# The attention's value sums cut into three bursts inside the unit, and ScalarE's rounds made a loop

### What does this kernel compute?

```python
def _L1_attn_ref(x, Wq, Wk, Wv, Wo):          # 16 heads of 8, T = 512
    q = (x @ Wq.T).reshape(B, T, H, Dh).transpose(0, 2, 1, 3)
    k = (x @ Wk.T).reshape(B, T, H, Dh).transpose(0, 2, 1, 3)
    v = (x @ Wv.T).reshape(B, T, H, Dh).transpose(0, 2, 1, 3)
    logits = jnp.einsum('bhqd,bhkd->bhqk', q, k) * scale
    logits = jnp.where(causal_mask, neg, logits)
    attn = _softmax(logits, axis=-1)
    out = jnp.einsum('bhqk,bhkd->bhqd', attn, v)
    out = out.transpose(0, 2, 1, 3).reshape(B, T, D)
    return out @ Wo.T
```

### What does the change do?

ScalarE's batches 1 to 5 of the attention, unrolled before, become a hardware loop, each round beginning with a one-column exponential (`warm`). On TensorE the sums of key tiles 1, 3 and 2 of the unit before now stand in two places, after chunk 1 and after chunk 2, and key tile 0 of the unit itself stands after its own chunk 7. The waits for the copied-out bank go with key tile 0. The two other edits keep the count of the dummy instructions and the last sums in step.

```diff
-                    warm(act, s, i + (BODIES if layer else 1), ACT.Gelu)
+                    warm(act, s, i + (BODIES + B - 2 if layer else 1), ACT.Gelu)
...
-            for b in range(1, B - 2):
+            with act.Fori(1, B - 2) as b:
+                warm(act, s, b + (BODIES - 1), ACT.Exp)
                 body(b, False, False, True)
+            warm(act, s, B - 2 + (BODIES - 1), ACT.Exp)
             body(B - 2, False, False, False)
...
-                    weights(n, gg, 1, 3, first)
-                    if gg == 3:
-                        pe.wait_ge(q["o_ready"], 2 * b + 1)
-                    elif gg == 1 and not first:
-                        pe.wait_ge(q["o_ready"], 2 * b)
+                    weights(n, gg, 1, 2, first)
                     if before:
-                        for kt in (0, 1, 3, 2):
-                            sums(*last_unit, kt, first)
+                        sums(*last_unit, 1, first)
+                    weights(n, gg, 2, 3, first)
+                    if before:
+                        sums(*last_unit, 3, first)
+                        sums(*last_unit, 2, first)
                     weights(n, gg, 3, 4, first)
...
-                    weights(n, gg, 7, 9, first)
+                    weights(n, gg, 7, 8, first)
+                    if gg == 2:
+                        pe.wait_ge(q["o_ready"], 2 * b + 1)
+                    elif gg == 0 and before:
+                        pe.wait_ge(q["o_ready"], 2 * b)
+                    sums(n, gg, b, 0, first)
+                    weights(n, gg, 8, 9, first)
...
-            for kt in (0, 1, 3, 2):
+            for kt in (1, 3, 2):
                 sums(G * B - 1, G - 1, B - 1, kt, False)
```

### Where does the old version spend its time?

The page is one execution under the profiler, slowest core; times in us unless marked ns, Lnnn a source line. Parts: engine busy times, 40 slices in busy tenths (PEclk is TensorE's granted clock), DMA queues, the critical chain, the costliest instruction groups (busy, mean ns, idle before and its releaser), DMA issues. The chain is left out here.

```text
span 933.6 us, 18387 instructions
## 1 busy us (share of the span) xinstructions
PE 784.0 (84%) x5585; PEld 601.8 (64%) x5585; DVE 598.0 (64%) x1378; ACT 518.4 (56%) x1098; POOL 424.2 (45%) x527
## 2 busy tenths in 40 slices
PE   2898833999759889999999999996557999999993
PEld 2566623988625546666666666654536999999773
DVE  5478844557649977778787777742740666678365
ACT  3466547666515566666676676664332665655541
POOL 2655467727468413242433332224367730472274
PEclk9999965999879989999999999997579999999997
DMA  5940013546354221313131322100013332342222
GB/s 143 366 130 1 18 45 98 164 127 163 85 175 125 69 87 46 106 34 101 34 110 42 102 67 69 35 1 1 13 41 98 96 103 67 92 117 62 83 68 65
DMA packets 82156, 80.45 MB, mean 86 GB/s; under 512 B 9856, under 2 KB 61758, under 8 KB 82110
## 3 DMA queue, kind: packets, MB, share of 16 engines
q1 hardware_dynamic: 73122, 62.68, 22.1%
q0 software_dynamic: 8192, 16.79, 6.3%
q10 hardware_dynamic: 796, 0.42, 0.2%
HBM read 41.06 MB, written 38.80 MB: 86 GB/s over the span
## 5 line engine op out<-in xcount | busy, mean ns | idle before, releaser
L1678 ACT ACTIVATE Pb<-ps,low 128x512 f32<-128x512 f32 x320 | 212.2, 688 | 135.3 <-PE ps L1775 91.1
L1556 DVE TENSOR_REDUCE m<-ps 128x4 f32<-128x1024 f32 x128 | 156.0, 1221 | 69.7 <-PE ps L1752 50.4
L935 POOL DMA_INDIRECT YG<-yslots,slot x128 | 130.4, 1019 | 134.6 <-issue 69.9
L1775 PE MATMUL ps<-Q,KZ 128*128 128x128 f32 (+3 forms) x512 | 161.3, 393 | 6.7 <-ACT Pb L1678 6.0
L392 POOL DMA_INDIRECT xslots<-XN,slot x128 | 125.6, 981 | 69.2 <-issue 37.6
L1487 POOL TENSOR_SCALAR_AFFINE_SELECT Pb<-Pb 128x512 f32<-128x512 f32 (+1 forms) x84 | 67.8, 807 | 177.1 <-ACT Pb L1678 176.6
L1341 PE MATMUL ps<-wdn,hb 128*128 128x128 f32 x960 | 133.8, 276 | 6.1 <-ACT hb L1160 5.7
L1163 ACT ACTIVATE hb<-ps,upb 128x128 f32<-128x128 f32 x320 | 91.5, 369 | 66.4 <-PE ps L1329 66.3
L1752 PE MATMUL ps<-KZ,Q 128*128 128x512 f32 x320 | 113.8, 434 | 14.3 <-DMA KZ<-terms 9.1
L1341 PEld LDWEIGHTS ps<-wdn,hb 128*128 128x128 f32 x960 | 120.1, 192 | 7.5 <-DVE yb L1193 7.0
L1775 PEld LDWEIGHTS ps<-Q,KZ 128*128 128x128 f32 x512 | 93.0, 193 | 46.1 <-ACT Pb L1678 22.0
(11 more groups left out here) (262 smaller groups left out, 1282.8 us busy)
## 6 DMA issues: line engine op xcount, KB each, us to landing
xt<-xslots SPq DMA_DIRECT2D x40, 256.0 KB
yslots<-yb SPq DMA_DIRECT2D x40, 256.0 KB, 2.5
terms<-high SPq DMA_DIRECT2D x32, 256.0 KB, 2.2
Q<-terms SPq DMA_DIRECT2D x128, 48.0 KB
KZ<-terms SPq DMA_DIRECT2D x128, 48.0 KB
xslots<-YG SPq DMA_DIRECT2D x2, 2560.0 KB, 11.7
terms<-low SPq DMA_DIRECT2D x16, 256.0 KB, 2.3
X<-in_L_attn_x_dram SPq DMA_DIRECT2D x4, 512.0 KB, 5.8
```

Of the source, the lines that this page charges most:

```text
L935: pool.indirect_dma_start(out=s.YG[:, TB * w + j, k, :], out_offset=None, in_=s.yslots[group][:, :], in_offset=bass.IndirectOffsetOnAxis(a ...
L1556: w = dve.tensor_reduce(top[:, :, (TB + 1, 3, TB, None, 1)[u]], ps.rearrange("p (t g k) -> p g t k", t=2, g=HG), AX.XY, ALU.max)
L1678: act.activation(Pb[:, NCH * (gg % 2) + c, :], bank(4 + c % 2), ACT.Exp, bias=s.low[:, :], scale=DH ** -0.5)\
L1775: w = pe.matmul(ps[:, col:col + T - kt * P], KZ[:, HG * gg + g, kt * P:kt * P + P], Q2[gg % 2][:, kt * P:T], start=True, stop=not masked)
```

### How long did it take before?

| | |
|---|---|
| time, median of 3 runs | 935.48 us (932.8 to 936.83) |
| profiled execution, its own time | 935.48 us |
| its span | 933.6 us |
| mean granted TensorE clock | 0.930 |
| TensorE matmuls busy | 784.0 us (84%) |
| VectorE busy | 598.0 us (64%) |
| ScalarE busy | 518.4 us (56%) |
| GpSimd busy | 424.2 us (45%) |
| `weights` chunks (L1775), TensorE | 512 matmuls, 161.3 us |
| `exps` (L1678), ScalarE | 320 of 688 ns, 212.2 us |
| `sums` (L1791), TensorE | 1024 matmuls, 78.5 us |
| 480 to 530 us, inside the attention: busy | TensorE 49.47, VectorE 37.71, ScalarE 34.21, GpSimd 15.74 us; clock 1.00 |

### What did the forecast say?

The prediction took TensorE to set the attention's pace, busy 49.5 of 50 us. It summed 935.5 + 22 (extra bursts) - 10 (covered wait) + 1 (ScalarE's loop), less some overlap of loads, to about 945 us, range 933 to 955.

### Faster or slower?

Run time went up by 0.83%.

With the change the kernel takes 943.64 us (median, 942.72 to 945.0), against 935.03 us for the kernel before on the same chip: a ratio of 1.0083, interval 1.0059 to 1.0105. Over all 13 executions of the kernel after that are on record the median is 942.72 us, which the ratio is closer to. It is slower by 0.8%, as forecast, and inside the range. Its profiled execution has a span of 941.1 us, against 933.6 us before.

What follows compares the result with a forecast made beforehand.

Steps and rivals of the forecast that it cites:

- an overlap of loads: Attention on TensorE: exposed loads partly overlap loads already bounding the 128-column matmuls; unsized in the prediction, 3.5 us taken off.
- An extra burst costs an entry and an exit of about 0.35 us: TensorE, each extra burst of sums: exposed narrow and wide weight loads, 0.7 us a unit, about 22 us over 32 units.
- Key tile 1's burst ahead of chunk 2 wins 0.3 us: TensorE between chunks 1 and 2: the burst covers the load's wait for ScalarE's exponential, 0.3 us a unit, about 10 us.
- Key tile 0's burst behind chunk 7 covers nothing: TensorE after chunk 7: an extra burst charged about 0.35 us, with no wait credited against it.
- GpSimd's masks come in time: GpSimd ahead of the early key tile 0 sums: its copies and masks come in time; no cost was added.
- Together the bursts cost 12 us net: TensorE over 32 units: about 22 us for extra bursts, against about 10 us for the covered wait.
- ScalarE's loop costs about 1 us: ScalarE, five loop rounds: a dummy exponential and a jump each, up to 2 us in all, partly hidden; 1 us summed.
- The strongest way to a faster kernel: Attention: extra loads hide, both ScalarE waits of a unit vanish, about 925 us; faster by over 0.5% had chance 0.20.
- the second wait: TensorE after chunk 3: a second wait for ScalarE, 31 waits in some 17 units; the forecast had it stay.

### Why the prediction came out right

The main cause of the measured outcome is the two extra bursts of value sums in each unit. (A unit is the work on four heads of one batch, four units a batch; its transposed scores are made in ten chunks, and its sums in four key tiles.) With the bursts alone, ScalarE unrolled as before, the kernel took 941.09 us against 934.61 us (ratio 1.0059); with ScalarE's loop alone, freed of its repeated table loads, it took 935.41 us against 935.98 us (ratio 0.9996). The forecast was 945 us, the time 943.64 us. Its direction and main cause held. That the number came so near is in part luck: three terms were off, in both directions, and the forecast's terms add to 948.5 us, from which 3.5 us was taken off for an overlap of loads that no row priced.

- **An extra burst costs an entry and an exit of about 0.35 us, as TensorE sets the pace.** Held: with key tile 0 alone moved behind chunk 7, the two units of a batch in which that burst covers no wait grew from 10.02 to 10.35 us and from 10.84 to 11.16 us. The trace of the kernel after shows where it goes: the 32-column weight load starts at 493.94 us, when the wide matmul of 493.43 us (0.58 us) is nearly over, and the wide load behind the burst at 494.72 us, when the sums (0.85 us from 493.94 us) are nearly over. The Trainium skill, "TensorEngine Tiling (Array Packing)", Key Properties, states that changing the tiling mode drains TensorE. By that rule each burst pays twice, and the trace agrees.
- **Key tile 1's burst ahead of chunk 2 wins 0.3 us by covering a wait on ScalarE.** Mis-sized: with the sums cut around chunk 2 alone, every unit took 0.22 to 0.23 us more, where 0.05 us was forecast. If the entry and exit are 0.33 us there too, the burst won about 0.12 us (an estimate). The profile's idle of 0.27 us ahead of chunk 2's load was idle time of the weight loads, while chunk 1's matmul was still running, so TensorE lost less than it says.
- **Key tile 0's burst behind chunk 7 covers nothing and costs its 0.35 us in full.** Wrong in half of the units: where TensorE transposes the sums soon afterwards, it had waited for VectorE (its addition out of the shared bank, and its division), these waits are gone from the trace, and the units took 0.26 and 0.17 us less. Moved alone the burst cost 0.22 us a batch (43.08 against 42.86 us), not 1.4 us, and the kernel took 936.73 us against 934.61 us. That GpSimd's masks come in time held but for the end: from 420 to 600 us no matmul of the sums waits for GpSimd, and in the whole trace of the kernel after there are 0.8 us of such waiting, all in the last unit and ahead of other key tiles.
- **Together the bursts cost 12 us net.** Measured 1.06 us a batch in the middle batches (43.92 against 42.86 us) and 6.5 us in the time. Less than that rate came about in the first batch, and 1.8 us came back at one place that the forecast did not look at: between batches 0 and 1 ScalarE makes a square root, and TensorE stands idle while two table loads pass. With the bursts alone the two units there took 18.01 + 14.24 = 32.25 us, against 17.02 + 17.03 = 34.05 us. The errors in the two terms before this one had opposite signs and partly cancelled.
- **ScalarE's loop costs about 1 us for its dummy and its jump.** Wrong step: without the table loads the loop cost 0.07 us a round and nothing that the time shows, but the table was loaded again in each of five rounds, 1.28 us each time, four of them too many. That cost 1.0 us a round in the old order (939.17 against 934.61 us) and 0.49 us in the new one, 2 us in all. One dummy exponential ahead of the loop took the four loads away. The Trainium skill, "ScalarE: Activation LUTs", What ACT_TABLE_LOAD costs, gives 1283 ns for the load, which the trace shows to the nanosecond, and 1380 ns of drain with it, which it doesn't: the load starts at 470.11 us, 0.02 us behind the exponential ahead of it, and the dummy at 471.40 us, 1.29 us after the load's start.

The traces add up. From the first to the last of the 32 additions that VectorE makes once a unit, the kernel before takes 342.98 us, the bursts alone 347.99 us and the whole change 350.13 us. So the bursts cost 5.0 us there (0.1 us in the first three steps, 1.8 us back in the next two, 6.7 us in the 26 behind), and the table loads 2.1 us. That is 7.1 us of the 7.5 us by which the spans of the two traces differ (941.1 against 933.6 us). The medians differ by 8.6 us, and the ratio's interval allows 5.5 to 9.8 us.

The strongest way to a faster kernel needed the extra loads to hide behind their neighbours and both ScalarE waits of a unit to vanish. Neither happened: the loads cost 0.33 us where no wait covered them, and the second wait is in the trace of the kernel after as before:

```profile
497.21 0.30 PEld L1777 LDWEIGHTS ps<-Q,KZ 128*128 128x128 f32 x2 [0.29 <-ACT Pb L1678]
```

### What carries over to other kernels?

In this kernel, splitting a block of work on the engine that sets the pace, to feed a follower more evenly, bought nothing by itself; such a cut can pay only where the piece lands on a wait of that engine that is longer than the piece's entry and exit, here 0.33 us for 32-column tiles among 128-column ones. Idle time in a weight load's bracket must be set against the matmul that ran meanwhile before it is counted as gain. And a loop on ScalarE should be entered with the table that its body leaves behind: in the old order one dummy ahead of the loop brought the ratio to the kernel before from 1.0053 (939.17 us) to 0.9996 (935.41 us).

### What was not expected of the hardware and its program?

In the old order, after TensorE had stood idle for 3.40 us between batches 0 and 1, the next burst took 3.96 us instead of 2.36 us. Timeline of the kernel before:

```profile
337.32 0.51 PE L1775 MATMUL ps<-Q,KZ 128*128 128x512 f32 x1 [3.40 <-ACT Pb L1678]
...
337.75 3.96 PE L1791 MATMUL ps<-Pb,Vz 128*32 128x512 f32 x32
```

The granted clock there was 0.72 from 338 to 344 us, a mixture of the levels of 1.2 and 2.4 GHz. With the whole change the same place looks like this:

```profile
336.46 0.85 PE L1793 MATMUL ps<-Pb,Vz 128*32 128x384 f32 x8
...
338.98 0.50 PE L1777 MATMUL ps<-Q,KZ 128*128 128x512 f32 x1 [1.67 <-ACT Pb L1678]
...
339.41 0.86 PE L1793 MATMUL ps<-Pb,Vz 128*32 128x128 f32 x16
```

One burst fills a part of the gap, 1.67 us of idleness are left, and the clock stayed at 1.00 from 338 to 344 us. ScalarE's wait of 1.08 us for VectorE ahead of the square root is gone too.

The 1.8 us that come back at this place go with the burst ahead of chunk 2. With key tile 0 alone moved behind chunk 7, the gap was 2.35 us, but the two units took 18.01 + 16.05 = 34.06 us, and nothing came back. With the sums cut around chunk 2 alone they took 16.85 + 15.42 = 32.27 us, as little as the 32.25 us of the three bursts alone, although the clock was 0.72 from 338 to 344 us there, as in the kernel before. So the return doesn't need the clock to stay up. What the clock gave in the whole change stays open, and so does why it stayed up: with the sums cut around chunk 2 alone the gap was only 1.60 us, and yet the clock was 0.50 from 340 to 342 us.
